# One phase of bf16 masks for two rounds of score products in an attention kernel

## What was changed

Two rounds are issued as one: first the score products of both, then all masks of both, for each part. `scores_t` keeps its three banks and its waits, ScalarE and VectorE are not touched, and `pv` stays behind the fourth round.

```diff
-            def beside(step, e, unit):
+            def beside(step, n, unit):
 
                 for part in range(2):
-                    if step:
-                        scores_t(*step, e, part)
-                    if unit:
-                        scores(*unit, e % PAIRS, part)
+                    for j in range(PAIRS):
+                        if step:
+                            scores_t(*step, PAIRS * n + j, part)
+                        if unit:
+                            scores(*unit, j, part)
                     for a in range(2):
-                        if step:
-                            future_masks(*step, e, part, a)
-                        if unit:
-                            score_masks(*unit, e % PAIRS, part, a)
+                        for j in range(PAIRS):
+                            if step:
+                                future_masks(*step, PAIRS * n + j, part, a)
+                            if unit:
+                                score_masks(*unit, j, part, a)
...
                         if step and unit and beside_second(*step):
                             two_beside(step, n, unit)
-                            if n == PER_STEP - 1 and SUM_ROUND < MAPS:
-                                pv(g, k)
-                            continue
-                        for j in range(PAIRS):
-                            if PAIRS * n + j == SUM_ROUND:
-                                pv(g, k)
-                            beside(step, PAIRS * n + j, unit)
-                    if SUM_ROUND == MAPS:
-                        pv(g, k)
+                        else:
+                            beside(step, n, unit)
+                    pv(g, k)
```

More of the change, by code:

```diff
@@ L757 @@
 LAG = 2
-SUM_ROUND = 4
 SLOTS = 2
@@ L1085, in two_beside @@
                             future_masks(*step, PAIRS * n + j, part, a)
-                for j in range(PAIRS):
-                    beside(None, j, unit)
+                beside(None, n, unit)
             def pv(g, s):
@@ L1129, in _ @@
             for n in range(UNITS_G):
-                for j in range(PAIRS):
-                    beside(None, j, (0, n))
+                beside(None, 0, (0, n))
             turn_rows(0)
             for n in range(EARLY - PAIRS * LAG):
-                for j in range(PAIRS):
-                    beside(None, j, (1, n))
+                beside(None, 0, (1, n))
             for n in range(PAIRS * LAG):
-                for j in range(PAIRS):
-                    beside((0, n // PAIRS), PAIRS * (n % PAIRS) + j, (1, EARLY - PAIRS * LAG + n))
+                beside((0, n // PAIRS), n % PAIRS, (1, EARLY - PAIRS * LAG + n))
             for g in range(GROUPS):
```

## The computation

```python
# layer 0: B, S, H = 2, 1024, 512; 32 heads of depth 16, 8 key/value heads, two maps for each head
s1 = jnp.einsum('bhqd,bhkd->bhqk', q1, k1) * scale + causal
s2 = jnp.einsum('bhqd,bhkd->bhqk', q2, k2) * scale + causal
a1 = jax.nn.softmax(s1.astype(jnp.float32), axis=-1).astype(q1.dtype)
a2 = jax.nn.softmax(s2.astype(jnp.float32), axis=-1).astype(q1.dtype)
aw = a1 - lam_full * a2
attn = jnp.einsum('bhqk,bhkd->bhqd', aw, v) * (1.0 - LAMBDA_INIT)
...
# layer 1: 16 heads of depth 32
scores = jnp.einsum('bhqd,bhkd->bhqk', q, k) / np.sqrt(HD).astype(np.float32)
scores = jnp.where(causal, scores, jnp.finfo(scores.dtype).min)
probs = jax.nn.softmax(scores, axis=-1)
out = jnp.einsum('bhqk,bkhd->bqhd', probs, v).reshape(b, s, d)
```

## Where the time went without the edit

| what | value |
|---|---|
| median of three runs | 2363.81 us (2361.8 to 2363.89) |
| the profiled execution: its time, its span | 2362.7 us, 2360.9 us |
| PE busy, share of the span | 2170.0 us, 92% |
| DVE busy | 1497.4 us, 63% |
| ACT busy | 1048.4 us, 44% |
| ACT exponentials (L1152) | 1440, 601 ns each |
| PE mask products (L1011 and L1061) | 2304 each, 226 and 225 ns |

### One profiled run, no edit

The page is one execution under the profiler, slowest core; times in us unless marked ns, Lnnn a source line. Parts: engine busy times, 40 slices in busy tenths (PEclk is TensorE's granted clock), DMA queues, the critical chain, the costliest instruction groups (busy, mean ns, idle before and its releaser), DMA issues. The chain is left out here.

```text
span 2360.9 us, 42742 instructions
## 1 busy us (share of the span) xinstructions
PE 2170.0 (92%) x16776; PEld 1449.5 (61%) x16776; DVE 1497.4 (63%) x1933; ACT 1048.4 (44%) x1900; POOL 255.2 (11%) x217
## 2 busy tenths in 40 slices
PE   3798796999999999999999999999976999999999
PEld 3677674655555555555555555555565888888887
DVE  4877874677777777777777766666235444334443
ACT  3343341266666666666666665556611111111010
POOL 1533531000000000000000000000000111111111
PEclk9898897599999999999999999999987999999999
DMA  5344436333333333332223454350082000000001
GB/s 181 143 158 163 151 152 171 42 47 47 47 47 47 47 45 47 45 44 44 44 42 45 81 112 96 84 115 9 11 341 65 27 28 20 7 27 27 27 1 71
DMA packets 96872, 173.81 MB, mean 74 GB/s; under 512 B 31706, under 2 KB 44634, under 8 KB 95722
## 3 DMA queue, kind: packets, MB, share of 16 engines
q1 hardware_dynamic: 96708, 171.50, 29.9%
HBM read 108.47 MB, written 61.15 MB: 72 GB/s over the span
## 5 line engine op out<-in xcount | busy, mean ns | idle before, releaser
L1152 ACT ACTIVATE att_probs<-att_scores_t 128x512 f32<-128x512 f32 x1440 | 786.2, 601 | 465.6 <-PE att_scores_t L1061 345.4
L998 PE MATMUL att_scores<-att_k_stack,att_q_stack 48*128 48x512 f32 (+5 forms) x1920 | 705.2, 420 | 44.2 <-DVE att_neg_tops L1193 19.8
L1048 PE MATMUL att_scores_t<-att_q_stack,att_k_stack 50*128 50x512 f32 (+5 forms) x1920 | 719.2, 423 | 10.3 <-ACT att_probs L1152 10.2
L1190 DVE TENSOR_REDUCE att_neg_tops<-att_scores 128x2 f32<-128x1024 f32 x480 | 564.7, 1220 | 103.8 <-PE att_scores L998 59.3
L1048 PEld LDWEIGHTS att_scores_t<-att_q_stack,att_k_stack 50*128 50x128 f32 (+1 forms) x1920 | 349.2, 188 | 254.9 <-ACT att_probs L1152 173.1
L1193 DVE TENSOR_REDUCE att_neg_tops<-att_scores 128x8 f32<-128x1024 f32 x240 | 293.9, 1224 | 195.1 <-PE att_scores L1011 189.3
L998 PEld LDWEIGHTS att_scores<-att_k_stack,att_q_stack 48*128 48x128 f32 (+1 forms) x1920 | 354.3, 192 | 101.7 <-DVE att_neg_tops L1190 41.2
L1099 PE MATMUL att_out<-att_probs,att_v_stack 128*32 128x512 f32 (+3 forms) x3840 | 385.5, 497 | 0.0
L1658 PE MATMUL ps_gate_up<-ht_all,win 128*128 128x512 f32 x1536 | 365.3, 390 | 16.0 <-DVE win L1734 16.0
L1011 PE MATMUL att_scores<-att_masks 64*128 64x128 bf16 (+1 forms) x2304 | 352.9, 226 | 0.0
L1061 PE MATMUL att_scores_t<-att_masks 64*128 64x128 bf16 (+1 forms) x2304 | 347.0, 225 | 0.0
(11 more groups left out here) (131 smaller groups left out, 1756.8 us busy)
## 6 DMA issues: line engine op xcount, KB each, us to landing
q_parts<-q_parts SPq DMA_DIRECT2D x48, 512.0 KB, 2.7
att_q_stack<-q_parts SPq DMA_DIRECT2D x192, 128.0 KB
k_parts<-q_parts SPq DMA_DIRECT2D x24, 512.0 KB, 3.0
att_k_stack<-k_parts SPq DMA_DIRECT2D x192, 64.0 KB
att_q_stack<-q_parts SPq DMA_DIRECT2D x24, 512.0 KB
att_k_stack<-k_parts SPq DMA_DIRECT2D x24, 512.0 KB
h_parts<-ht SPq DMA_DIRECT2D x16, 512.0 KB, 3.3
ht_all<-h_parts SPq DMA_DIRECT2D x2, 4096.0 KB, 24.1
```

What stands on the lines that cost most here:

```text
L998: mm = nc.tensor.matmul(ps_s[:, bank_s + j, to:to + width], q, k, start=True, stop=diagonal is None)
L1048: mm = nc.tensor.matmul(ps_t[:, n % BANKS, to:to + width], k, q, start=True, stop=diagonal is None)
L1152: nc.scalar.activation(probs[:, (NS * g + s) % PROBS, map_of(g, s, e)], ps_t[:, n % BANKS], ACT.Exp, scale=layer_of(g).scale).then_inc(exp ...
L1190: nc.vector.tensor_reduce(tops[:, par, maps, to], ps_s[:, bank:bank + 2], AX.X, ALU.max, negate=True).then_inc(freed, 1)
```

## Timing with the edit

The edit cost 2.3% of the run time.

The changed kernel takes 2416.03 us (median of 4 runs, 2414.54 to 2418.83), the kernel before 2362.97 us on the same chip: ratio 1.0226, 95% interval 1.0208 to 1.0244. It is slower by 53 us. The profiled execution has a span of 2413.6 us, against 2360.9 us.

A forecast was written before the change was run, and what follows sets the result against it. TensorE's instruction order was taken to set the end in the attention. Layer 0's 66 us loss less 15 us, with layer 1 near even, was put at 2418 us (3 us of it without a term), range 2372 to 2446 us.

The forecast's parts named there:

- masked one-part step: Layer 0, two per group: late first exponential moves the fourth product from 1.38 to 1.66 us; about 0.33 us lost each.
- masked two-part step: Layer 0: fourth product moves from 1.98 to near 2.07 us, with both rounds' second part still behind it; about 0.47 us lost.
- all three two-part steps alike: Masked steps of a layer 0 group: each of the three was priced at the same loss of about 0.47 us.
- all 32 groups of layer 0: Attention of layer 0: five masked steps lose 2.1 us in each of 32 groups, 66 us.
- Steps without masks: Layer 0 attention: given no term; only two one-part and three two-part masked steps per group were counted as losing.
- The 15 us taken off for waits that the pause would hide: Attention: the new pause hides some waits that other steps have now, so 15 us come off the loss.
- 66 - 15 = 51 us: Layer 0 net: 66 us lost over 32 groups, less 15 us for hidden waits.
- A turn: TensorE's change from f32 products to bf16 masks: about 0.1 us; 16 fewer per layer 0 group would be worth some 50 us.
- Layer 1: Attention of layer 1: with its longer rounds, the change should be within 5 us of even.
- The strongest way to the other side: Exponential starts earlier, fourth product hardly waits, half of the saved turns are left: 2340 us; chance of faster 0.13.

## Looking back

### Why the prediction was right in its outcome, and where a step of it was off

A step of the attention has four rounds of score products, made in one part or in two, and then the product with the values. In a masked step bf16 masks follow the f32 products; a turn is the change from the one to the other, and pairing two rounds halves the turns.

The main cause of the 53 us is a wait. `scores_t` has three banks, and the fourth product of a step needs the bank that the first round's exponential reads. Pairing puts the second round's products and one of its masks ahead of the end of the first round's masks, so that exponential starts later, and at the same time brings the fourth product forward. TensorE, whose next instruction is that product, stands still: its waits for exponentials rose from 10.2 us to 73.5 us. With half of the product with the values put into that gap these waits fell to 1.1 us, and the kernel with paired rounds became 19 us faster than the one with single rounds and the same cut (2392.88 against 2411.88 us). With the first round's exponential cut from 512 to 256 columns pairing cost 27.5 us and not 53 us. Both show the cause.

The prediction was 2418 us, slower; measured were 2416.03 us. Its points:

- For a masked one-part step it had the first round's last mask 0.71 us after the step's first product, the fourth product at 1.66 us and 0.33 us lost. That was right: measured were 0.70 us, 1.66 us, and 0.35 and 0.39 us lost in the two steps.
- For a masked two-part step it had the fourth product near 2.07 us and 0.47 us lost. That was right for two of three: 2.08 us, and 0.50 us lost in each.
- The third of them is where a step failed. The prediction took all three two-part steps alike. In the third four transposes lie between the second and the third round, and a wait for VectorE ahead of the fourth product; there the exponential has time, and the step became 0.28 us shorter instead of 0.47 us longer. That is 0.75 us in each group, about 22 us over 30 groups.
- It counted the loss in all 32 groups of layer 0. The last two lost nothing (34.53 to 34.48 us and 37.46 to 37.19 us), since most of their `scores_t` products were in pairs before the change; that is 4 us.
- Steps without masks were taken to be untouched. The one behind a masked two-part step lost 0.31 us, 9 us over 30 groups, since ScalarE's copy of the output now comes later and pushes the exponentials behind it.
- The 15 us taken off for waits that the pause would hide had no row behind it. TensorE's waits for row maxima fell from 26.7 us to 21.3 us, so about 5 us of such hiding shows. The rest stood in for the errors above: 22 and 4 us too much, 9 us too little. So the sum came out closer than its terms, and this was luck: predicted for layer 0 were 66 - 15 = 51 us, measured some 49 us (1.63 us in each of 30 groups, and 0.3 us given back in the last two). The 51 us lead from 2363.81 us to 2415 us; the other 3 us up to 2418 us have no term.
- A turn was estimated at 0.1 us. It is 0.07 us: the step with the transposes gained 0.28 us for four, and a pair of rounds in a masked one-part step takes 0.79 us against 0.86 us before. The term entered the sum only through the start of the last mask.
- Layer 1 was to be within 5 us of even. It lost 0.69 us in a group, 5.5 us for eight, just outside.
- The strongest way to the other side (the exponential is early enough, turns are gained) did not come in the kernel as it was changed, but it did where the place allowed it: with rounds paired in the step with the transposes alone the kernel took 2353.9 us against 2364.31 us.

The Trainium skill, "Perfetto Trace Analysis", section "Optimization Strategy", says that consistent bubbles, the same gap repeating on an engine that should be saturated, can mean that SBUF or PSUM ran out for the next tile. Here the trace agrees: the gap before the fourth product, 0.40 us and 0.52 us in two neighbouring steps, comes back in group after group and is a wait for one of three banks.

### What to carry to other kernels

Before two rounds of products are issued as one to save turns of TensorE (changes from f32 products to bf16 masks), count how many banks lie between a product and its reader. With three banks and pairs, the second product of a pair waits for the first reader of the pair just before it, and that reader starts only when nearly the whole of its pair has been issued. Pair where other work already stands between two pairs, and leave the rest single; the saving itself is read from a step in which nothing waits. When steps of one kind are priced by one sum, look at what else stands in each of them first.

### What was not expected of the hardware

Cutting the product with the values into two visits for each step cost 49 us with single rounds, where 32 us were expected. That is 0.14 us for each of 360 steps, although it also took away the waits of `scores_t` for exponentials (10.2 us before; none is listed with the cut). The time of one visit points to that size: from its start to the next product a visit took 0.57 us with 256 columns and 0.99 us with 512 in the kernel before, which leaves some 0.15 us that does not go with the columns (an estimate). How much of that is the second entry into these products, how much shorter instructions and how much the wait for the copy of the output (7.3 us) was not taken apart.
